# The largest weight over all partitions found by TensorE and VectorE instead of GpSimd, with another order of VectorE's work in the prologue

## The chip, the cores and the metric

The kernel runs on one core of a Trainium2 chip. The metric is the device time of one execution in microseconds (us), the median of several. Five engines take part, each with its own instruction stream, and they meet only at semaphores: TensorE (PE in the profile), VectorE (DVE), ScalarE (ACT), GpSimd (POOL) and SyncE (SP, which here only starts DMAs).

## The reference

The program is one graph-attention layer followed by one mixture-of-experts layer, over 4096 rows of width 256.

```python
def _L0_gnn_ref(neuron_states, adjacency, Wq, Wk, Wv):
    q = neuron_states @ Wq.T
    k = neuron_states @ Wk.T
    v = neuron_states @ Wv.T
    mask = adjacency.T
    scores = jnp.where(mask, q @ k.T, NEG)
    attn = jax.nn.softmax(scores, axis=1)
    attn = jnp.where(mask, attn, 0.0)
    return attn @ v
...
    x = x + _L0_gnn_ref(_layernorm(x, axis=-1), adj, L0_gnn_Wq, L0_gnn_Wk, L0_gnn_Wv)
    x = x + _L0_ffn_ref(_layernorm(x, axis=-1)[None], ...)[0]   # 8 experts, the best 2 per row
```

## The kernel before

Every product of the reference is made from fp16 pairs: a number is split into a high part and a low part, and three of the four products are added. So that the weights fit into fp16, they are first scaled by a power of two, which comes from the largest absolute value of the weights. The product of the query and key weights is formed first (`M`, eight fp32 matmuls into `ps_a`, L768), and the scale of `M` and that of the value weights `wv_sb` are found at run time.

**The prologue** works on the 4096 rows in `GROUPS` = 8 groups of four tiles of 128 rows. For each group i:
- VectorE takes mean and variance (`statistics(i)`, L1264 and L1268);
- GpSimd takes the inverse root of the variance (`first_norm(i)`, L621 and L623);
- VectorE normalises into `xn` (L1295, four instructions);
- ScalarE makes the high part `xn_w[0]` (L1070);
- GpSimd makes the low part `xn_w[1]` (L636, `s_xlo`);
- TensorE transposes both (`transposes(i)`, L783);
- ScalarE copies them to `kT` (L1073, L1075);
- TensorE multiplies the group before with the value weights (`values(i - 1)`, L800);
- ScalarE and VectorE evict the result (L1081, L1323).

Buffers `xn` and `xn_w` have two places each, so group i may use its place when group i - 2 has left it. After group 7 come the first queries (`queries(0, ...)`, L809), and then the first scores (L834).

**The weights' scale** is found in between. VectorE reduces `ps_a` and `wv_sb` along the free axis to one number for each partition (L1304, L1307, `s_amax`). GpSimd takes the maximum over the 128 partitions (L642, `s_amax_all`). VectorE makes the scales of it with five small instructions (`weight_scales()`, L1278 to L1282, `s_scale`). ScalarE waits for `s_scale` before it makes the weights' high parts (L1063, L1065), and these stand in its program ahead of the high part of group 1. VectorE then makes the weights' low parts (L1313, L1317).

All orders are written out by hand: each engine's program is a plain loop over the groups, with these extra steps at i = 0 or i = 1. SyncE starts the loads of x and of the weights first, then the adjacency (L480), and last eight long fills of `ys_d` with zeros (L490).

**The rest** is attention (16 blocks of 256 queries by 8 groups of keys, TensorE's L834 and L861), with the routing of rows to experts worked in, and then the experts (L940 to L1001).

Of the kernel before, what the change touches and what calls it, by code (L numbers as in the profile page):

```python
# [10 lines left out]
ALU = mybir.AluOpType  # L11
ACT = mybir.ActivationFunctionType
AX = mybir.AxisListType
RMAX = bass.bass_isa.ReduceOp.max

P = 128
EPS = 1e-5
# [59 lines left out]
def layer(nc, x, adj, wq, wk, wv_t, gate_t, weights, x1_d, xs_d, ys_d, out, kept, REGION, WIDES, NARROWS):  # L77
# [9 lines left out]
    GROUPS = TILES // KT  # L87
# [46 lines left out]
    with ctx:  # L134
        def sb(name, shape, dt):
            return place_1.enter_context(nc.sbuf_tensor(name, shape, dt))
# [4 lines left out]
        def sem(name):  # L141
            return ctx.enter_context(nc.semaphore(name))
# [5 lines left out]
        ps_a, ps_b = ps_misc[:, 0, :], ps_misc[:, 1, :]  # L148
# [11 lines left out]
        ident = sb("ident", [P, P], fp32)  # L160
        ident16 = kept["ident16"]
        ones = sb("ones", [P, P], fp32)
# [50 lines left out]
        def early(width, dt=fp32):  # L213
            words = width if dt == fp32 else width // 2
            piece = flat[:, taken[0]:taken[0] + words]
            taken[0] += words
            return piece if dt == fp32 else piece.bitcast(dt)
# [10 lines left out]
        var = early(TILES)  # L228
        rstd = early(TILES)
        amax = early(2)  # L230
        amax_all = early(2)
        assert taken[0] <= SLOTS * GW


# [21 lines left out]
        def col(i):  # L256
            return scales[:, i:i + 1]
# [18 lines left out]
        s_chain = sem("s_chain")  # L276
        s_m_ps = sem("s_m_ps")
        s_amax = sem("s_amax")
        s_amax_all = sem("s_amax_all")
        s_scale = sem("s_scale")  # L280
        s_whi = sem("s_whi")
# [299 lines left out]
        def _(pool):  # L581
# [43 lines left out]
            def first_norm(i):  # L625
                cut = slice(i * KT, (i + 1) * KT)
                inverse_root(rstd[:, cut], mv[:, cut, 1], var[:, cut], s_mv, s_var, s_rstd, i + 1)

            first_norm(0)
            for i in range(GROUPS):  # L630

                pool.wait_ge(s_xn, i + 1)
                pool.wait_ge(s_xhi, i + 1)
                if i >= 2:
                    pool.wait_ge(s_tr, i - 1)
                pool.tensor_tensor(xn_w[1][:, i % 2, :, :], xn[:, i % 2, :, :], xn_w[0][:, i % 2, :, :], ALU.subtract  # L636
                                   ).then_inc(s_xlo, 1)
                if i == 0:
                    first_norm(1)

                    pool.wait_ge(s_amax, 2)
                    pool.partition_all_reduce(amax_all, amax, P, RMAX).then_inc(s_amax_all, 1)  # L642
                if i + 2 < GROUPS:
                    first_norm(i + 2)

# [117 lines left out]
        def _(pe):  # L763

            pe.wait_ge(s_w, 48)
            for c in range(DC):
                for k in range(DC):
                    last = pe.matmul(ps_a[:, c * D:(c + 1) * D], wq_sb[:, k, c * P:(c + 1) * P], wk_sb[:, k, :],  # L768
                                     start=(k == 0), stop=(k == DC - 1))
# [3 lines left out]
            def transposes(i):  # L773

                pe.wait_ge(s_xhi, i + 1)
                pe.wait_ge(s_xlo, i + 1)
                if i >= 2:
                    pe.wait_ge(s_khi, i - 1)
                    pe.wait_ge(s_klo, i - 1)
                for h in range(2):  # L780
                    for c in range(DC):
                        for s in range(KT):
                            last = pe.transpose(tr_ps[i % 2][h][:, c, s * P:(s + 1) * P],  # L783
                                                xn_w[h][:, i % 2, s, c * P:(c + 1) * P], ident16[:, :])
                last.then_inc(s_tr, 1)
# [18 lines left out]
            def queries(b, bank):  # L804

                terms = [(k, a, w) for k in range(DC) for a, w in TERMS]
                for c in range(DC):
                    for i, (k, a, w) in enumerate(terms):
                        last = pe.matmul(bank[:, c * QB:(c + 1) * QB], m_w[w][:, k, c * P:(c + 1) * P],  # L809
                                         kT[a][:, k, b * QB:(b + 1) * QB],  # L810
                                         start=(i == 0), stop=(i == len(terms) - 1))
                last.then_inc(s_q_ps, 1)

            for i in range(GROUPS + 1):
                if i < GROUPS:
                    transposes(i)
                if i == GROUPS:
                    pe.wait_ge(s_khi, GROUPS - 1)
                    pe.wait_ge(s_klo, GROUPS - 1)
                    queries(0, first_q)  # L820
                if i >= 1:
                    values(i - 1)
# [429 lines left out]
        def _(dve):  # L1252
            chain = [0]

            def link(ins):

                chain[0] += 1
                ins.then_inc(s_chain, 1)
                dve.wait_ge(s_chain, chain[0])

            def statistics(i):
                dve.wait_ge(s_x_load[i], 16)
                for t in range(i * KT, (i + 1) * KT):
                    last = dve.bn_stats(stats[:, t, :], x_all[:, t, :])  # L1264
                last.then_inc(s_stats, 1)
                dve.wait_ge(s_stats, i + 1)
                for t in range(i * KT, (i + 1) * KT):
                    last = dve.bn_aggr(mv[:, t, :], stats[:, t, :])  # L1268
                last.then_inc(s_mv, 1)
# [5 lines left out]

            def weight_scales():

                link(dve.tensor_scalar(amax, amax_all, 2.0 ** -100, None, ALU.max))  # L1278
                link(dve.tensor_single_scalar(amax.bitcast(u32), amax.bitcast(u32), 0x7F800000, ALU.bitwise_and))
                link(dve.tensor_scalar(scales[:, INV_M:INV_V + 1], amax, 2.0 ** -8, None, ALU.mult))  # L1280
                link(dve.reciprocal(scales[:, S_M:S_V + 1], scales[:, INV_M:INV_V + 1]))
                dve.tensor_scalar(scales[:, EXP_SCALE:OUT_SCALE + 1], scales[:, INV_M:INV_V + 1], 4.0, None, ALU.mult  # L1282
                                  ).then_inc(s_scale, 1)
                dve.wait_ge(s_scale, 1)

            statistics(0)
            for i in range(GROUPS + 3):
                if i < GROUPS:
                    dve.wait_ge(s_rstd, i + 1)
                    if i >= 2:  # L1290
                        dve.wait_ge(s_xhi, i - 1)
                        dve.wait_ge(s_xlo, i - 1)
                    for s in range(KT):
                        t = i * KT + s
                        last = dve.tensor_scalar(xn[:, i % 2, s, :], x_all[:, t, :], mv[:, t, 0:1], rstd[:, t:t + 1],  # L1295
                                                 ALU.subtract, ALU.mult)
                    last.then_inc(s_xn, 1)
                if i == 0:
                    statistics(1)
                if i + 2 < GROUPS:  # L1300
                    statistics(i + 2)
                if i == 0:
                    dve.wait_ge(s_m_ps, 1)
                    dve.tensor_reduce(amax[:, 0:1], ps_a, axis=AX.X, op=ALU.max,  # L1304
                                      apply_absolute_value=True).then_inc(s_amax, 1)
                    dve.wait_ge(s_w, 48)
                    dve.tensor_reduce(amax[:, 1:2], wv_sb.rearrange("p c d -> p (c d)"), axis=AX.X, op=ALU.max,  # L1307
                                      apply_absolute_value=True).then_inc(s_amax, 1)
                    dve.wait_ge(s_amax_all, 1)
                    weight_scales()  # L1310
                if i == 1:
                    dve.wait_ge(s_whi, 1)
                    dve.scalar_tensor_tensor(m_w[1][:, :, :].rearrange("p c d -> p (c d)"), ps_a, col(S_M),  # L1313
                                             m_w[0][:, :, :].rearrange("p c d -> p (c d)"), ALU.mult, ALU.subtract
                                             ).then_inc(s_wlo, 1)
                    dve.wait_ge(s_whi, 2)
                    dve.scalar_tensor_tensor(wv_w[1], wv_sb, col(S_V), wv_w[0], ALU.mult, ALU.subtract  # L1317
                                             ).then_inc(s_wlo, 1)
                if i == GROUPS + 2:
                    query_low(0, 0, first_q)  # L1320
                if i >= 3:
                    dve.wait_ge(s_vhi, i - 2)
                    dve.scalar_tensor_tensor(val[1][:, (i - 3) * KT:(i - 2) * KT, 0:D], v_ps[(i - 3) % 2], 0.25,  # L1323
                                             val[0][:, (i - 3) * KT:(i - 2) * KT, 0:D],
                                             ALU.mult, ALU.subtract).then_inc(s_vlo, 1)
# [477 lines left out]
```

## Time and profile before

| | |
|---|---|
| median of 3 executions | 1264.25 us (1263.06 to 1264.38) |
| the profiled execution | 1262.93 us, of which the span of instructions is 1260.8 us |
| granted TensorE clock, mean over the span | 0.983 |
| TensorE busy | 1190.0 us (94%) |
| VectorE busy | 936.2 us (74%) |
| ScalarE busy | 681.3 us (54%) |
| GpSimd busy | 463.6 us (37%) |

The span is counted from the first instruction's start. The busy shares are means over the prologue, the attention and the experts together, which have different limits; the change lies in the first 70 us only, so that stretch has to be read by itself, instruction by instruction.

### The profile page before, as it was taken

The numbers are of one execution on the slowest core, as the hardware profiler recorded it, in microseconds if no ns is written. First come the engines' busy times: TensorE is split into PE (matmuls) and PEld (weight loads), VectorE is DVE, ScalarE is ACT, GpSimd is POOL, SyncE is SP. The second block draws the span as 40 slices with busy tenths as digits, with TensorE's granted clock in tenths as the row PEclk, the third lists the DMA queues.
The fourth block names the chain that finished last, engine by engine and source line by source line (L and its number), as shares of the span: only waits on it lengthen the run. The fifth ranks groups of instructions, "written<-read, shape, count | busy, mean of one in ns | idle before, by whom it ended". The sixth has DMA issues, their size and how long they took to land. (4 is left out here: it accounts for less than half of the span.)

```text
span 1260.8 us, 29132 instructions
## 1 busy us (share of the span) xinstructions
PE 1190.0 (94%) x10676; PEld 1014.0 (80%) x10676; DVE 936.2 (74%) x1720; ACT 681.3 (54%) x1074; POOL 463.6 (37%) x376
## 2 busy tenths in 40 slices
PE   1899999999999999999999988869999999999996
PEld 1788888888888888888888877658888888866664
DVE  4879999999999999999999998673333553344442
ACT  2746566666666666566666657434434334444552
POOL 3600004203303311320330234789989500560486
PEclk7999999999999999999999999999999999999998
DMA  9601022022121212220220113637655224561478
GB/s 312 226 14 56 9 52 77 23 64 69 41 63 52 61 43 52 63 68 26 70 83 11 36 43 102 163 109 183 176 148 143 68 77 102 122 110 39 77 140 188
DMA packets 159222, 112.27 MB, mean 89 GB/s; under 512 B 70768, under 2 KB 152944, under 8 KB 159088
## 3 DMA queue, kind: packets, MB, share of 16 engines
q1 hardware_dynamic: 133008, 64.92, 19.9%
q0 software_dynamic: 16256, 36.19, 11.7%
q10 hardware_dynamic: 9824, 9.31, 2.3%
q8 instruction: 93, 1.52, 0.5%
q14 instruction: 41, 0.34, 0.1%
HBM read 59.85 MB, written 37.03 MB: 77 GB/s over the span
## 5 line engine op out<-in xcount | busy, mean ns | idle before, releaser
L861 PE MATMUL ps_out<-val_hi,p_hi 128*128 128x257 f16 x1024 | 282.3, 276 | 5.2 <-DVE x_io L1349 4.1
L861 PE MATMUL ps_out<-val_hi,p_lo 128*128 128x257 f16 x1024 | 280.1, 274 | 0.0
L834 PE MATMUL ps_scores<-qT_hi,kT_lo 128*128 128x256 f16 x1024 | 279.1, 273 | 0.0
L834 PE MATMUL ps_scores<-qT_lo,kT_hi 128*128 128x256 f16 x1024 | 279.1, 273 | 0.0
L834 PE MATMUL ps_scores<-qT_hi,kT_hi 128*128 128x256 f16 x1024 | 279.0, 272 | 0.0
L861 PE MATMUL ps_out<-val_lo,p_hi 128*128 128x256 f16 x1024 | 278.6, 272 | 0.0
L1639 DVE SCALAR_TENSOR_TENSOR ps_ab<-act_a,ps_ab 128x256 f32<-128x256 f32 x213 | 91.3, 429 | 241.4 <-ACT act_a L1189 241.2
L1138 ACT ACTIVATE e_sb<-t_sb,scales 128x1024 f32<-128x1024 f32 x128 | 146.9, 1148 | 170.9 <-DVE t_sb L1484 170.8
L940 PE MATMUL ps_ab<-xs_both,w_both 128*128 128x256 f16 x1800 | 222.9, 274 | 2.1 <-issue 1.3
L621 POOL TENSOR_SCALAR rstd<-mv 128x2 f32<-128x2 f32 x16 | 14.8, 922 | 557.1 <-DVE mv L1362 557.1
L1189 ACT ACTIVATE act_a<-ps_ab 128x256 f32<-128x256 f32 x213 | 81.8, 384 | 226.4 <-PE ps_ab L940 182.0
L940 PEld LDWEIGHTS ps_ab<-xs_both,w_both 128*128 (+1 forms) x1800 | 177.0, 98 | 23.9 <-issue 1.6
L1091 ACT ACTIVATE mask<-stage 128x1024 bf16<-128x1024 uint8 x128 | 135.1, 1055 | 74.5 <-DVE t_sb L1503 66.5
L1503 DVE TENSOR_TENSOR t_sb<-ps_scores,mask 128x1024 f32<-128x1024 f32 x128 | 155.4, 1214 | 4.7 <-PE ps_scores L834 3.7
L1484 DVE TENSOR_TENSOR t_sb<-t_sb,m_row 128x1024 f32<-128x1024 f32 x128 | 155.5, 1215 | 0.2 <-issue 0.2
L1493 DVE TENSOR_TENSOR p_lo<-e_sb,p_hi 128x1024 f16<-128x1024 f32 x128 | 155.7, 1216 | 0.0
L1142 ACT ACTIVATE p_hi<-t_sb,scales 128x1024 f16<-128x1024 f32 x128 | 145.1, 1133 | 0.0
L960 PE MATMUL ps_y<-w_both,h_t 128*128 (+1 forms) x900 | 123.9, 274 | 12.1 <-DVE h_t L1644 7.4
L1454 DVE TENSOR_TENSOR run_max<-run_max,t_sb 128x1024 f32<-128x1024 f32 x96 | 116.6, 1215 | 1.0
L861 PEld LDWEIGHTS ps_out<-val_hi,p_hi 128*128 128x128 f16 x1024 | 99.7, 97 | 21.4 <-DVE x_io L1349 7.2
L861 PEld LDWEIGHTS ps_out<-val_lo,p_hi 128*128 128x128 f16 x1024 | 101.3, 99 | 14.7
L861 PEld LDWEIGHTS ps_out<-val_hi,p_lo 128*128 128x128 f16 x1024 | 99.0, 97 | 15.1
(234 smaller groups left out, 1848.7 us busy)
## 6 DMA issues: line engine op xcount, KB each, us to landing
stage<-in_w_t POOLq DMA_DIRECT2D x24, 768.0 KB, 5.5
stage<-in_adj SPq DMA_DIRECT2D x64, 256.0 KB, 2.8
ys_d<-zero SPq DMA_DIRECT2D x7, 1152.0 KB, 11.8
ys_d<-y_sb ACTq DMA_DIRECT2D x25, 256.0 KB
t_sb<-in_x SPq DMA_DIRECT2D x8, 512.0 KB, 8.0
x_io<-in_x SPq DMA_DIRECT2D x16, 256.0 KB, 3.5
x_d<-x_io SPq DMA_DIRECT2D x16, 256.0 KB, 2.2
ys_d<-y_sb ACTq DMA_DIRECT2D x21, 128.0 KB
```

Of the source, the lines that this page charges most:

```text
L834: last = pe.matmul(ps_s[n % 2][:, s, :], kT[a][:, c, kt * P:(kt + 1) * P], q_t[w][:, r, c, :], start=(i == 0), stop=(i == len(terms) - 1))
L861: last = pe.matmul(ps_o[q][:, 0:width], (p_hi, p_lo)[a][:, slot, s * QB + q * P:s * QB + (q + 1) * P], val[w][:, kt, 0:width], start=(g == ...
L940: last = pe.matmul(ps_ab[hc % BU][:, i, :], w_13[w][:, bass.ds(e, 1), c, hc // CH, at:at + P].rearrange("p e n -> p (e n)"), xs_both[:, b ...
L960: last = pe.matmul(ps_y[q][:, 0:D], h_w[a][:, hc % BU, q * P:(q + 1) * P], w_2[w][:, bass.ds(e, 1), hc, :].rearrange("p e n -> p (e n)"), ...
L1091: act.activation(mask[:, n % 2, :].rearrange("p (s q) -> p s q", s=KT), adj_sb[:, g, :, h * QB:(h + 1) * QB], ACT.Copy, scale=BIG, bias=-B ...
L1138: act.activation(e_sb[:, (n - SUB_LAG) % 2, :], t_sb[:, slot, :], ACT.Exp, scale=col(EXP_SCALE)).then_inc(s_exp, 1)
L1142: act.activation(p_hi[:, (n - SUB_LAG) % RING, :], t_sb[:, slot, :], ACT.Exp, scale=col(EXP_SCALE)).then_inc(s_phi, 1)
L1454: dve.tensor_tensor(run_max[:, :], before, t_sb[:, n, :], ALU.max).then_inc(s_max, 1)
L1484: dve.tensor_tensor(part, part, row, ALU.subtract).then_inc(s_sub, 1)
L1493: dve.tensor_tensor(p_lo[:, (n - LO_LAG) % RING, :], e_sb[:, (n - LO_LAG) % 2, :], p_hi[:, (n - LO_LAG) % RING, :], ALU.subtract).then_inc ...
L1503: dve.tensor_tensor(t_sb[:, n, :], ps_s[n % 2][:, :, :].rearrange("p s q -> p (s q)"), mask[:, n % 2, :], ALU.add).then_inc(s_evac, 1)
L1639: dve.scalar_tensor_tensor(ps_ab[bank][:, 1, :], act_a[:, k % BU, :], H_SCALE, ps_ab[bank][:, 1, :], ALU.mult, ALU.mult).then_inc(s_hid, 1)
```

## The change

The maximum over partitions leaves GpSimd. TensorE transposes the 128 by 2 table `amax` into 2 rows of 128 (`ps_b`, L817 of the new file); VectorE reduces each row to one number (L1323) and multiplies it into a 2 by 2 identity (L1325); TensorE multiplies a 2 by 128 block of ones with that, which puts both numbers on all 128 partitions (L819); and VectorE reads them from PSUM as it makes the scales (L1288). On VectorE the order changes too: the two reductions along the free axis now come before `statistics(2)`, and the scales are made after the normalisation of group 1 and before `statistics(3)`.

```diff
@@ GpSimd, loop over the groups
                 if i == 0:
                     first_norm(1)
-
-                    pool.wait_ge(s_amax, 2)
-                    pool.partition_all_reduce(amax_all, amax, P, RMAX).then_inc(s_amax_all, 1)
                 if i + 2 < GROUPS:
                     first_norm(i + 2)
@@ TensorE
+            def largest_weights():
+
+                pe.wait_ge(s_amax, 2)
+                pe.transpose(ps_b[0:2, 0:P], amax, ident[:, :]).then_inc(s_amax_t, 1)
+                pe.wait_ge(s_amax_diag, 1)
+                pe.matmul(ps_b[:, P:P + 2], ones[0:2, :], amax_diag[0:2, :], start=True, stop=True
+                          ).then_inc(s_amax_all, 1)
+
             for i in range(GROUPS + 1):
                 if i < GROUPS:
                     transposes(i)
+                if i == 0:
+                    largest_weights()
@@ VectorE
-                link(dve.tensor_scalar(amax, amax_all, 2.0 ** -100, None, ALU.max))
+                link(dve.tensor_scalar(amax, ps_b[:, P:P + 2], 2.0 ** -100, None, ALU.max))
@@ VectorE, loop over the groups, after the normalisation of group i
+                if i == 1:
+                    dve.wait_ge(s_amax_all, 1)
+                    weight_scales()
                 if i == 0:
                     statistics(1)
-                if i + 2 < GROUPS:
-                    statistics(i + 2)
-                if i == 0:
                     dve.wait_ge(s_m_ps, 1)
                     dve.tensor_reduce(amax[:, 0:1], ps_a, axis=AX.X, op=ALU.max,
                                       apply_absolute_value=True).then_inc(s_amax, 1)
                     dve.wait_ge(s_w, 48)
                     dve.tensor_reduce(amax[:, 1:2], wv_sb.rearrange("p c d -> p (c d)"), axis=AX.X, op=ALU.max,
                                       apply_absolute_value=True).then_inc(s_amax, 1)
-                    dve.wait_ge(s_amax_all, 1)
-                    weight_scales()
+                if i + 2 < GROUPS:
+                    statistics(i + 2)
+                if i == 0:
+                    dve.wait_ge(s_amax_t, 1)
+                    dve.tensor_reduce(amax_row[0:2, :], ps_b[0:2, 0:P], axis=AX.X, op=ALU.max).then_inc(s_amax_row, 1)
+                    dve.wait_ge(s_amax_row, 1)
+                    dve.tensor_scalar(amax_diag[0:2, :], ident[0:2, 0:2], amax_row[0:2, 0:1], None, ALU.mult
+                                      ).then_inc(s_amax_diag, 1)
```

On GpSimd, from `first_norm(1)` to `first_norm(3)`, the program before reads as follows. All the names are pieces of `t_sb`; L621 and L623 are `first_norm`, L636 is the low part of group 1, and rows named ISA are instructions of GpSimd's own, two of them without operands.

```order
L621 TENSOR_SCALAR t_sb<-t_sb 128x4 [waits s_mv,s_const]
L623 TENSOR_TENSOR t_sb<-t_sb,powers 128x4 [waits s_var]
L642 ISA
L642 ISA t_sb<-t_sb 128x2 [waits s_amax]
L621 ISA
L621 TENSOR_SCALAR t_sb<-t_sb 128x4 [waits s_mv,s_const]
L623 TENSOR_TENSOR t_sb<-t_sb,powers 128x4 [waits s_var]
L636 TENSOR_TENSOR t_sb<-t_sb 128x1024 [waits s_xhi,s_xn]
```

The same place of the changed program (L624, L626 and L639 are L621, L623 and L636 of before):

```order
L624 TENSOR_SCALAR t_sb<-t_sb 128x4 [waits s_mv,s_const]
L626 TENSOR_TENSOR t_sb<-t_sb,powers 128x4 [waits s_var]
L624 TENSOR_SCALAR t_sb<-t_sb 128x4 [waits s_mv,s_const]
L626 TENSOR_TENSOR t_sb<-t_sb,powers 128x4 [waits s_var]
L639 TENSOR_TENSOR t_sb<-t_sb 128x1024 [waits s_xhi,s_xn]
```

All three ISA rows are gone, the two without operands with the one that reduced.

On VectorE, from `statistics(2)` to the second half of `statistics(3)`, before (L1264 and L1268 are `statistics`, L1304 and L1307 the reductions, L1278 to L1282 the scales, L1295 the normalisation of group 1):

```order
L1264 BN_STATS t_sb<-t_sb 128x6 [waits s_x_load2]
L1268 BN_AGGR t_sb<-t_sb 128x2 [waits s_stats]
L1304 TENSOR_REDUCE t_sb<-ps_misc 128x1 [waits s_m_ps]
L1307 TENSOR_REDUCE t_sb<-t_sb 128x1 [waits s_w]
L1278 TENSOR_SCALAR t_sb<-t_sb 128x2 [waits s_amax_all]
L1281 RECIPROCAL scales<-scales 128x2 [waits s_chain]
L1282 TENSOR_SCALAR scales<-scales 128x2 [waits s_chain]
L1295 TENSOR_SCALAR t_sb<-t_sb 128x256 [waits s_rstd,s_scale]
L1264 BN_STATS t_sb<-t_sb 128x6 [waits s_x_load3]
```

And in the changed program, from the reductions on (ten lines further down the file, so that L1274 is L1264, L1305 is L1295, L1288 to L1292 are the scales, and L1323 and L1325 are new):

```order
L1314 TENSOR_REDUCE t_sb<-ps_misc 128x1 [waits s_m_ps]
L1317 TENSOR_REDUCE t_sb<-t_sb 128x1 [waits s_w]
L1274 BN_STATS t_sb<-t_sb 128x6 [waits s_x_load2]
L1278 BN_AGGR t_sb<-t_sb 128x2 [waits s_stats]
L1323 TENSOR_REDUCE t_sb<-ps_misc 2x1 [waits s_amax_t]
L1325 TENSOR_SCALAR t_sb<-ident,t_sb 2x2 [waits s_amax_row]
L1305 TENSOR_SCALAR t_sb<-t_sb 128x256 [waits s_rstd]
L1288 TENSOR_SCALAR t_sb<-ps_misc 128x2 [waits s_amax_all]
L1292 TENSOR_SCALAR scales<-scales 128x2 [waits s_chain]
L1274 BN_STATS t_sb<-t_sb 128x6 [waits s_x_load3,s_scale]
```

The reductions moved ahead of `statistics(2)`, and the normalisation of group 1 moved ahead of the scales.

## Rows read from the trace of the kernel before

**Rows 1.** The page's head: span, and busy time of each engine.

```profile
span 1260.8 us, 29132 instructions
PE 1190.0 (94%) x10676; PEld 1014.0 (80%) x10676; DVE 936.2 (74%) x1720; ACT 681.3 (54%) x1074; POOL 463.6 (37%) x376
```

**Rows 2.** Busy time in one stretch of the attention: PE, PEld, DVE, ACT, POOL, clock, DMA.

```profile
160.00:260.00 100.00, 100.00 (x930) 88.38 (x929) 95.80 (x145) 63.30 (x72) 24.48 (x20) 1.00 0.21 57
```

**Rows 3.** Timeline of GpSimd: start, duration, instruction, idle before it and its releaser.

```profile
10.93 2.12 POOL L636 TENSOR_TENSOR t_sb<-t_sb 128x1024 f16<-128x1024 f32 x1 [2.65 <-ACT t_sb L1070]
...
13.42 1.01 POOL L623 TENSOR_TENSOR t_sb<-t_sb,powers 128x4 f32<-128x4 f32 x1
20.11 0.37 POOL L642 PARTITION_ALL_REDUCE t_sb<-t_sb  x1 [5.68 <-issue]
29.15 0.19 POOL L621 TENSOR_SCALAR t_sb<-t_sb 128x4 f32<-128x4 f32 x1 [8.66 <-issue]
...
30.47 2.12 POOL L636 TENSOR_TENSOR t_sb<-t_sb 128x1024 f16<-128x1024 f32 x1
...
32.95 1.01 POOL L623 TENSOR_TENSOR t_sb<-t_sb,powers 128x4 f32<-128x4 f32 x1
```

**Rows 4.** Timeline of VectorE in the same stretch.

```profile
11.34 1.37 DVE L1264 BATCH_NORM_STATS2 t_sb<-t_sb 128x6 f32<-128x256 f32 x4
...
13.04 0.66 DVE L1304 TENSOR_REDUCE t_sb<-ps_misc 128x1 f32<-128x512 f32 x1
13.62 0.68 DVE L1307 TENSOR_REDUCE t_sb<-t_sb 128x1 f32<-128x512 f32 x1
20.52 0.17 DVE L1278 TENSOR_SCALAR t_sb<-t_sb 128x2 f32<-128x2 f32 x1 [6.22 <-POOL t_sb L642]
...
21.53 1.38 DVE L1295 TENSOR_SCALAR t_sb<-t_sb 128x256 f32<-128x256 f32 x4
...
24.56 0.72 DVE L1313 SCALAR_TENSOR_TENSOR m_lo<-ps_misc,scales,m_hi 128x512 f16<-128x512 f32 x1
25.20 0.74 DVE L1317 SCALAR_TENSOR_TENSOR t_sb<-t_sb,scales 128x512 f16<-128x512 f32 x1
30.52 3.19 DVE L1295 TENSOR_SCALAR t_sb<-t_sb 128x256 f32<-128x256 f32 x4 [4.58 <-POOL t_sb L623]
```

**Rows 5.** Timeline of ScalarE, from the first high part to the first eviction.

```profile
9.73 1.06 ACT L1070 ACTIVATE t_sb<-t_sb 128x1024 f16<-128x1024 f32 x1 [7.63 <-DVE t_sb L1295]
21.53 0.69 ACT L1063 ACTIVATE m_hi<-ps_misc,scales 128x512 f16<-128x512 f32 x1 [10.74 <-DVE scales L1282]
...
22.95 1.06 ACT L1070 ACTIVATE t_sb<-t_sb 128x1024 f16<-128x1024 f32 x1
...
38.20 1.02 ACT L1081 ACTIVATE val_hi<-ps_misc 128x1024 f16<-128x1024 f32 x1 [1.57 <-PE ps_misc L800]
```

**Rows 6.** Timeline of TensorE: weights' product, transposes of groups 0 and 1, first scores.

```profile
8.69 3.78 PE L768 MATMUL ps_misc<-t_sb 128*128 128x256 f32 x8 [8.69 <-DMA t_sb<-in_wv_t]
13.20 1.05 PE L783 MATMUL ps_scores<-ident,t_sb 128*128 128x128 f16 x16 [0.73 <-POOL t_sb L636]
32.73 1.86 PE L783 MATMUL ps_scores<-ident,t_sb 128*128 128x128 f16 x16 [18.48 <-POOL t_sb L636]
...
67.61 0.27 PE L834 MATMUL ps_scores<-qT_hi,kT_hi 128*128 128x256 f16 x1
```

**Rows 7.** TensorE in two stretches: length, busy time, granted clock, DMA share, GB/s.

```profile
16.00:18.00 2.00, 0.00 (x0) 0.50 1.16 306
...
32.00:34.00 2.00, 1.26 (x13) 0.50 1.09 387
```

**Rows 8.** TensorE's fp32 transposes in the attention: busy us, mean ns, idle before.

```profile
L842 PE MATMUL ps_misc<-ident,block_max 128*128 128x128 f32 x32 | 7.2, 308 | 4.2 <-DVE block_max L1515 4.2
```

**Rows 9.** Adjacency loads: SyncE's issue in the timeline, and issue to landing.

```profile
11.92 8.60 SPq L480 DMA_DIRECT2D stage<-in_adj  x8
```

```profile
stage<-in_adj SPq DMA_DIRECT2D x8, 256.0 KB, 5.9
```

More of the change, by code:

```diff
@@ L13 @@
 AX = mybir.AxisListType
-RMAX = bass.bass_isa.ReduceOp.max
 P = 128
@@ L230, in layer @@
         amax = early(2)
-        amax_all = early(2)
+        amax_row = early(1)
+        amax_diag = early(2)
         assert taken[0] <= SLOTS * GW
@@ L278, in layer @@
         s_amax = sem("s_amax")
+        s_amax_t = sem("s_amax_t")
+        s_amax_row = sem("s_amax_row")
+        s_amax_diag = sem("s_amax_diag")
         s_amax_all = sem("s_amax_all")
```

## The prediction

> **What bounds the kernel now.** I read the page's head first: TensorE is busy 94% of the span [rows 1]. Then the table of stretches: from 160 to 260 us TensorE is busy all 100 us at full granted clock, VectorE 95.80 us [rows 2]. The attention is TensorE's. Nothing of the change lies there, so a gain or loss in the prologue reaches the end one for one, unless the prologue waits for something that comes at a fixed time. The prologue ends, for this purpose, with the first scores at 67.61 us [rows 6].
>
> Next the four timelines of the first 70 us. TensorE ends the transposes of group 0 at 13.20 + 1.05 = 14.25 us and starts those of group 1 at 32.73, after 18.48 us idle, released by GpSimd's low part of group 1, L636 [rows 6]. That one started at 30.47, and in front of it GpSimd shows two holes, both put down to "issue", which is no wait that the profile shows: 5.68 us ahead of the reduction over partitions at 20.11, and 8.66 us between it and the next small instruction at 29.15; the reduction itself took 0.37 us [rows 3]. The reader is to see that an instruction of 0.37 us stands in a stretch of 29.15 - 14.43 = 14.7 us, in which GpSimd does nothing else. VectorE's two inputs to it were ready at 13.62 + 0.68 = 14.30 us [rows 4], so the first hole is not a wait for data: GpSimd's previous instruction ended at 14.43. ScalarE waited 10.74 us for the scales and started the weights' high parts at 21.53 [rows 5]. VectorE then waited again, 4.58 us, for GpSimd's inverse root of group 2 [rows 4].
>
> **What is removed.** The reduction and both holes. That the holes go with it is read from the order of instructions: the two operand-less ISA rows beside the reduction, one ahead and one behind, exist only in the program before. The GPSIMD Engine Reference of the Trainium skill (2.1, Instruction dispatch) says that the first call of a freshly loaded GpSimd kernel pays about 6 us of code load that no instruction of the profile shows. The first hole of 5.68 us agrees with that [rows 3]; the second is longer and stands in front of an ordinary instruction.
>
> **What is added, and the new chain, step by step.** I follow the engines to the new start of GpSimd's L636 of group 1, since all later groups hang on it.
>
> 1. Reductions along the free axis. They now stand right behind `statistics(1)`, which ends where `statistics(2)` began, at about 11.34 us, and wait for the weights' product, which ends at 8.69 + 3.78 = 12.47 [rows 4, 6]. With 0.13 us for the hand-over (ScalarE's high part ended at 10.79, GpSimd started at 10.93 [rows 3, 5]) they start at 12.6 and take 14.30 - 13.04 = 1.26 us: done at 13.86.
> 2. `statistics(2)` took 13.04 - 11.34 = 1.70 us: 13.8 to 15.5. TensorE meanwhile finishes the transposes of group 0 at 14.25 and transposes `amax`. No such instruction stands in the trace with 2 columns; the nearest is the 128x128 fp32 transpose of 308 ns [rows 8], which bounds it from above as nothing bounds it from below. Either way it ends before 15.0, under `statistics(2)`, and costs nothing. Without that cover it would cost its 0.3 us and a hand-over.
> 3. The row reduction (2 partitions, 128 elements) has 0.17 us (a tiny operation) and 0.66 us (128x512 from PSUM) as its bounds [rows 4]; I take 0.3. The 2x2 multiply is a tiny one, 0.2 with its semaphore. Done at 16.0; with bounds, 15.9 to 16.4.
> 4. The spreading matmul runs on TensorE, 0.3 us by [rows 8] with a weight load and a hand-over each way, ready by 16.6. It is covered by VectorE's normalisation of group 1, 16.0 to 17.3 (1.38 us, of which the last 0.08 overlaps the next) [rows 4]. That normalisation ran alone before; now GpSimd's inverse root of group 2 runs beside it (`statistics(2)` ends at 15.5, so about 15.6 to 16.9). Does that slow it? VectorE's normalisation of group 2, beside GpSimd's long L636, took 3.19 us instead of 1.38; L636 ended at 32.59 and the normalisation 1.12 us later, with the inverse root of 32.95 beside it for its last part [rows 3, 4]. So the long instruction holds it up, and the small one doesn't. I take 0; if it held, it would add at most 0.9.
> 5. The scales took 21.53 - 20.52 = 1.01 us [rows 4]: 17.3 to 18.3. Reading PSUM instead of SBUF is worth under 0.1.
> 6. ScalarE: from the scales to the end of group 1's high part it took 22.95 + 1.06 - 21.53 = 2.48 us [rows 5]: 18.3 to 20.8.
> 7. GpSimd: its inverse root of group 2 is long done. L636 of group 1 starts at 20.9, where it started at 30.47. **The shift is 9.55 us.**
>
> Is anything late next? VectorE, behind the scales, does `statistics(3)` (1.7, to 20.0) and the weights' low parts (25.94 - 24.56 = 1.38, to 21.4), then the normalisation of group 2, at 21.4 against GpSimd's 20.9. Before, both began at the same time, 30.52 and 30.47 [rows 3, 4]; since the normalisation in any case can't get on until L636 is over (at 23.0 now), and ends 1.12 us after it, the 0.5 us is covered. So from here every engine stands as it did, 9.55 us earlier. `statistics(3)` to `(7)` need x, issued ahead of the adjacency, whose last issue ends at 11.92 + 8.60 = 20.52 and lands 5.9 us later, at 26.4 [rows 9]; the first mask is needed at about 58. On TensorE, `transposes(1)` stands behind the two new instructions, but these are over at 16.6 and it starts at 23.1. On SyncE nothing moves.
>
> TensorE's clock: granted 0.50 (1.2 of 2.4 GHz) already in 16 to 18 us, after it stopped at 14.25, and still 0.50 when group 1's transposes came [rows 6, 7]. In the new kernel its last work ends at 16.6, and the next starts 6.5 us later, so I expect the half clock again and the same slow start.
>
> **Sum.** 1262.93 - 9.55 = 1253.4 us against the profiled execution. The median of the three runs is 1.32 us above that execution, so 1264.25 - 9.55 = 1254.7 us, and this is the forecast. Its own range: the terms of 3 and 4 move it by -0.1 to +1.3, the clock by up to -1.6 (rival B), the runs of before spread over 1.3 us, and VectorE's meetings with L636 in the six later groups may fall out differently by 1 us either way: 1252.4 to 1257.2.
>
> **Rivals.**
>
> A. *The second hole stays.* The 8.66 us is not tied to the reduction but is something that GpSimd must do once before its third inverse root. For it: the profile names no cause. Against it: the operand-less row ahead of L621 is gone. Price: hole from 14.4 to 23.1, inverse root to 24.4, L636 of group 1 at 24.4 instead of 30.47: a gain of 6.1 us, 1258.2 us. The page quoted above is on this side: one code load of some 6 us would explain only the first hole.
>
> B. *TensorE comes back warm.* The two small instructions keep the clock up. Then the slow start goes. ScalarE waited 1.57 us for the first values at 38.20 [rows 5]; that is the most that can be had, since its other inputs come from VectorE and GpSimd. At the most 1254.7 - 1.6 = 1253.1 us. Against it: the clock fell within 2 us of the last work before, and now 6.5 us pass.
>
> C. *Gained and not kept.* The first scores wait for something fixed. Only the adjacency could be it, and it has over 30 us of room (26.4 against 58); it would have to land at 67.6 to take all. 1264 us, no change.
>
> D. *Slower.* GpSimd's code loads move instead of going: the indirect DMAs that scatter the rows, in the routing of each block, now pay the holes, 5.68 + 8.66 = 14.3 us, at their first use or at each. While the attention runs, GpSimd is busy 24.48 of 100 us [rows 2] and would hide it; behind the last block the experts wait for the routing, and there it would count. It decides if it falls on that last scatter: +14.3 - 9.55 = +4.8, 1269.0 us; the break-even is 9.55 us. Against it: the scatters stand in both programs behind the same instructions, with no operand-less row ahead of them in either.
>
> E. *The change doesn't do what it says.* Both holes are GpSimd's own and stay, and only the 0.37 us goes. Then L636 of group 1 starts where it did, less 0.4 us, and the new chain on TensorE and VectorE, some 1 us (0.3 + 0.3 + 0.2 + 0.3, steps 2 to 4), is hidden under the holes: 1263.9 us, no change; if it isn't hidden, 1265.3. Against it stand the ISA rows again. The GPSIMD Engine Reference of the Trainium skill (4, When to use GPSIMD) calls a cross-partition reduce something that GpSimd is the only option for. By that rule the detour would be the loss of 1 us; the trace prices the reduction with its surroundings at 14.7 us [rows 3] and does not agree.
>
> **How the numbers follow.** Forecast 0.80, A 0.06, B 0.06, C 0.03, D 0.03, E 0.02. Faster by over 0.2% (2.5 us, about what a measurement of this kernel can tell from no change) in the forecast, A and B: 0.92. Same: C and E, 0.05. Slower: 0.03. Range: the forecast's own with B inside it, stretched to A: 1252.0 to 1258.4.
>
> **What would show it.** In the profile after: no reduction on GpSimd and no idle of several us between its inverse roots of groups 1 and 2 (A if there is); the inverse root of group 2 at about 15.6; VectorE's scales at 17.3, ScalarE's weights at 18.3; L636 of group 1 at 20.9; TensorE's transposes of group 1 at 23.1, at half clock (B if not); first scores at 58.1; span about 1251.3. The prediction is wrong if GpSimd's hole stands somewhere else, or if the first scores come at 58 and the span is not 9 to 10 us shorter.

## The result, and the profile after

The changed kernel took 1255.02 us in the median of four executions (1254.27 to 1256.19) against 1264.32 us (1263.06 to 1264.55) for the kernel before. The ratio is 0.9932, with a 95% interval of 0.9917 to 0.9948: faster by 6.6 to 10.5 us. The two profiled executions took 1254.76 and 1262.93 us, 8.17 us apart; the profiles have to explain this smaller number. Forecast was 1254.7 us, by a shift of 9.55 us.

The page's head. It answers to [rows 1]:

```profile
span 1252.9 us, 29135 instructions
PE 1193.2 (95%) x10679; PEld 1015.5 (81%) x10679; DVE 937.2 (75%) x1722; ACT 681.0 (54%) x1074; POOL 464.2 (37%) x375
```

GpSimd's timeline, to be held against [rows 3] (L624 and L626 are the inverse root, L639 is the low part):

```profile
13.40 1.01 POOL L626 TENSOR_TENSOR t_sb<-t_sb,powers 128x4 f32<-128x4 f32 x1
15.59 0.19 POOL L624 TENSOR_SCALAR t_sb<-t_sb 128x4 f32<-128x4 f32 x1 [1.18 <-DVE t_sb L1278]
15.87 1.30 POOL L626 TENSOR_TENSOR t_sb<-t_sb,powers 128x4 f32<-128x4 f32 x1
20.42 2.71 POOL L639 TENSOR_TENSOR t_sb<-t_sb 128x1024 f16<-128x1024 f32 x1 [3.25 <-ACT t_sb L1080]
```

The reduction and both its holes are gone, and what idle time is left there (1.18 and 3.25 us) has a releaser by name: GpSimd now waits for data. The low part of group 1 starts at 20.42 instead of 30.47 us. It took 2.71 instead of 2.12 us, so it ended at 23.13 instead of 32.59: 9.46 us earlier.

VectorE, against [rows 4]:

```profile
12.42 0.69 DVE L1314 TENSOR_REDUCE t_sb<-ps_misc 128x1 f32<-128x512 f32 x1 [1.01 <-PE ps_misc L768]
...
15.35 0.25 DVE L1323 TENSOR_REDUCE t_sb<-ps_misc 2x1 f32<-2x128 f32 x1
15.63 0.22 DVE L1325 TENSOR_SCALAR t_sb<-ident,t_sb 2x2 f32<-2x2 f32 x1
15.77 1.36 DVE L1305 TENSOR_SCALAR t_sb<-t_sb 128x256 f32<-128x256 f32 x4
17.06 0.14 DVE L1288 TENSOR_SCALAR t_sb<-ps_misc 128x2 f32<-128x2 f32 x1
...
20.41 0.74 DVE L1333 SCALAR_TENSOR_TENSOR t_sb<-t_sb,scales 128x512 f16<-128x512 f32 x1
21.07 3.18 DVE L1305 TENSOR_SCALAR t_sb<-t_sb 128x256 f32<-128x256 f32 x4
```

The row reduction and the 2 by 2 product took 0.25 and 0.22 us and stand without idle time between their neighbours. ScalarE, against [rows 5]:

```profile
18.04 0.69 ACT L1073 ACTIVATE m_hi<-ps_misc,scales 128x512 f16<-128x512 f32 x1 [7.26 <-DVE scales L1292]
...
19.24 1.04 ACT L1080 ACTIVATE t_sb<-t_sb 128x1024 f16<-128x1024 f32 x1
...
29.88 1.02 ACT L1091 ACTIVATE val_hi<-ps_misc 128x1024 f16<-128x1024 f32 x1 [2.71 <-PE ps_misc L800]
```

The reader is to see two things here. Group 1's normalisation ended at 15.77 + 1.36 = 17.13, but ScalarE has the weights ahead of it in its program, and took it up only at 19.24. And the first eviction of values waited 2.71 us for TensorE, where it waited 1.57 before. TensorE shows why, against [rows 6]; L817 and L819 are the two new instructions, the last two L783 rows the transposes of groups 1 and 2:

```profile
14.08 0.27 PE L817 MATMUL ps_misc<-ident,t_sb 128*2 128x128 f32 x1
15.90 0.58 PE L819 MATMUL ps_misc<-t_sb,ones 2*128 2x2 f32 x2 [1.55 <-DVE t_sb L1325]
23.28 1.86 PE L783 MATMUL ps_scores<-ident,t_sb 128*128 128x128 f16 x16 [6.80 <-POOL t_sb L639]
...
29.68 1.06 PE L783 MATMUL ps_scores<-ident,t_sb 128*128 128x128 f16 x16
...
59.28 0.27 PE L844 MATMUL ps_scores<-qT_hi,kT_hi 128*128 128x256 f16 x1
```

The same transposes of group 2 in the kernel before:

```profile
38.00 1.06 PE L783 MATMUL ps_scores<-ident,t_sb 128*128 128x128 f16 x16
```

Group 1's transposes start 9.45 us earlier than before. Group 2's stand at 29.68 us, right behind the values of group 0; before they stood at 38.00. That is 8.32 us earlier, and the first scores are 67.61 - 59.28 = 8.33 us earlier. So 1.13 us were lost between the two sets of transposes, in which TensorE has a fixed amount of work and no idle time. The granted clock, after and then before (columns as in [rows 7]):

```profile
26.00:28.00 2.00, 2.00 (x11) 0.50 1.08 385
28.00:30.00 2.00, 2.00 (x17) 0.68 1.09 385
```

```profile
35.00:36.00 1.00, 1.00 (x7) 0.50 1.09 386
36.00:37.00 1.00, 1.00 (x9) 0.80 1.08 386
37.00:38.00 1.00, 1.00 (x11) 1.00 1.09 387
```

After, the clock is back at about 29.3 us (0.68 means 0.36 of the last stretch at full clock), 6.0 us after the restart at 23.28; before, it was back at about 36.4, 3.7 us after the restart at 32.73. More of the values of group 0 ran at 1.2 GHz.

How much each slow start held TensorE up is read from GpSimd's low part of group 2, which the transposes of group 2 need; after, then before:

```profile
25.47 2.13 POOL L639 TENSOR_TENSOR t_sb<-t_sb 128x1024 f16<-128x1024 f32 x1 [0.97 <-issue]
```

```profile
34.93 2.13 POOL L636 TENSOR_TENSOR t_sb<-t_sb 128x1024 f16<-128x1024 f32 x1 [0.97 <-issue]
```

After, these data were ready at 27.60 and TensorE came at 29.68, 2.08 us later. Before, they were ready at 37.06 and TensorE came at 38.00, 0.94 us later. GpSimd still had 34.93 - 25.47 = 9.46 us of shift here, so the loss begins at TensorE, and the difference of the two delays, 1.14 us, is all of it.

### The profile page after: what moved, and what is told of

Its sections match the earlier page's. It is cut to its first block and busy times, and to the rows that moved or that the text cites. A ratio compares the mean times of both kernels' runs of the same rounds, so it can differ in the third digit from the quotient of the medians.

```text
span 1252.9 us, 29135 instructions
## 1 busy us (share of the span) xinstructions
PE 1193.2 (95%) x10679; PEld 1015.5 (81%) x10679; DVE 937.2 (75%) x1722; ACT 681.0 (54%) x1074; POOL 464.2 (37%) x375
## 5 line engine op out<-in xcount | busy, mean ns | idle before, releaser
L624 POOL TENSOR_SCALAR rstd<-mv 128x2 f32<-128x2 f32 x16 | 14.7, 921 | 557.4 <-DVE mv L1378 557.4
L871 PEld LDWEIGHTS ps_out<-val_lo,p_hi 128*128 128x128 f16 x1024 | 101.4, 99 | 14.8
L871 PEld LDWEIGHTS ps_out<-val_hi,p_lo 128*128 128x128 f16 x1024 | 99.1, 97 | 15.2
```

The lines of the kernel that those rows point to most:

```text
L871: last = pe.matmul(ps_o[q][:, 0:width], (p_hi, p_lo)[a][:, slot, s * QB + q * P:s * QB + (q + 1) * P], val[w][:, kt, 0:width], start=(g == ...
```

## Experiments

All were timed against the kernel before on the same chip, whose median was 1263.36 us for the first four and 1263.37 for the last four.

**1. The reduction on TensorE, VectorE's order as before.** The edit to the changed kernel, VectorE's loop:

```diff
-                if i == 1:
-                    dve.wait_ge(s_amax_all, 1)
-                    weight_scales()
                 if i == 0:
                     statistics(1)
+                if i + 2 < GROUPS:
+                    statistics(i + 2)
+                if i == 0:
                     ... # the two reductions along the free axis
-                if i + 2 < GROUPS:
-                    statistics(i + 2)
-                if i == 0:
                     ... # row reduction and 2 by 2 product
+                    dve.wait_ge(s_amax_all, 1)
+                    weight_scales()
```

> One part alone: the maximum over partitions by TensorE and VectorE, but VectorE's order as before (statistics of group 2 first, then the reductions, and the scales ahead of the normalisation of group 1). Theory 1 (the gain is the two holes on GpSimd, and the new order is worth little): GpSimd's low part of group 1 starts between 19.4 and 20.5 us, the scales come at about 16.9, first scores within 1.5 us of 59.28, and the time is 1253 to 1256 us. Rival (the new order is needed for the gain, since VectorE now waits for TensorE twice with nothing to do): low part of group 1 at 22 us or later and over 1257 us.

Measured: 1252.07 us (1251.55 to 1252.84), ratio 0.9904 (0.9888 to 0.9919). That is below the range expected, and the first scores lay 1.80 us from those of the changed kernel, where 1.5 at most was expected. VectorE first, then ScalarE and GpSimd:

```profile
14.66 0.28 DVE L1320 TENSOR_REDUCE t_sb<-ps_misc 2x1 f32<-2x128 f32 x1 [0.36 <-PE ps_misc L817]
14.98 0.22 DVE L1322 TENSOR_SCALAR t_sb<-ident,t_sb 2x2 f32<-2x2 f32 x1
15.67 0.16 DVE L1288 TENSOR_SCALAR t_sb<-ps_misc 128x2 f32<-128x2 f32 x1 [0.47 <-PE ps_misc L819]
...
20.34 1.62 DVE L1332 SCALAR_TENSOR_TENSOR t_sb<-t_sb,scales 128x512 f16<-128x512 f32 x1
```

```profile
16.67 0.69 ACT L1073 ACTIVATE m_hi<-ps_misc,scales 128x512 f16<-128x512 f32 x1 [5.88 <-DVE scales L1292]
...
18.09 1.06 ACT L1080 ACTIVATE t_sb<-t_sb 128x1024 f16<-128x1024 f32 x1
```

```profile
19.29 2.12 POOL L639 TENSOR_TENSOR t_sb<-t_sb 128x1024 f16<-128x1024 f32 x1 [3.49 <-ACT t_sb L1080]
```

VectorE does wait twice for TensorE, but for 0.36 and 0.47 us only, and has the scales at 16.67 instead of 18.04 us. The weights' high parts and group 1's normalisation then run side by side, on two engines, and GpSimd starts its low part 1.13 us earlier and is not held up in it. The first scores came at 57.48 us, 1.80 us earlier than with the new order. The engine change alone gives the whole gain, and the new order takes some of it back: the executions of the two kernels, 1251.55 to 1252.84 and 1254.27 to 1256.19 us, don't overlap.

**2. The new order, the reduction left on GpSimd.** The edit to the kernel before:

```diff
+                if i == 1:
+                    dve.wait_ge(s_amax_all, 1)
+                    weight_scales()
                 if i == 0:
                     statistics(1)
+                    ... # the two reductions along the free axis
                 if i + 2 < GROUPS:
                     statistics(i + 2)
-                if i == 0:
-                    ... # the two reductions along the free axis
-                    dve.wait_ge(s_amax_all, 1)
-                    weight_scales()
```

> The other part alone: VectorE's new order, with the reduction over partitions left on GpSimd. Theory 1 (GpSimd's holes set the time): both holes stay, the low part of group 1 starts at 30.5 us as before, 1264 us, no change. Rival (the scales' place on VectorE is a part of the gain): the reduction or the low part of group 1 comes at least 1 us earlier, and the time is 1263 us or less.

Measured: 1263.59 us, ratio 1.000 (0.9991 to 1.0009). GpSimd:

```profile
20.87 0.37 POOL L642 PARTITION_ALL_REDUCE t_sb<-t_sb  x1 [6.29 <-issue]
29.34 0.19 POOL L621 TENSOR_SCALAR t_sb<-t_sb 128x4 f32<-128x4 f32 x1 [8.10 <-issue]
...
30.66 2.12 POOL L636 TENSOR_TENSOR t_sb<-t_sb 128x1024 f16<-128x1024 f32 x1
```

Alone the order changes nothing that can be measured: the holes are there, the low part of group 1 starts at 30.66, and the time is that of the kernel before.

**3. A reduction that nobody uses, at the old place.** It reads a constant table, and its result goes nowhere:

```diff
                 if i == 0:
                     first_norm(1)
+                    pool.partition_all_reduce(unused[:, :], powers[:, 0:2], P, RMAX).then_inc(s_unused, 1)
                 if i + 2 < GROUPS:
                     first_norm(i + 2)
```

> The changed kernel, with a reduction over partitions of a constant table put back on GpSimd at the old place; its result is used by nobody, and it waits for nothing. Theory 1 (the cost is GpSimd's time around the reduction, not the wait for its result): holes of about 5.7 and 8.7 us return, the low part of group 1 starts at about 29.5 to 30.5 us, and 8 to 10 us of the gain are lost: 1263 to 1265 us. Rival (what was gained is the earlier scales, 18.04 in place of 21.53): under 4 us lost, below 1259 us.

Measured: 1263.85 us, ratio 1.000 (0.9991 to 1.0009). The whole gain is gone, and the low part of group 1 starts at 30.91, somewhat later than expected. GpSimd:

```profile
20.75 0.75 POOL L646 PARTITION_ALL_REDUCE unused<-powers  x1 [6.30 <-DVE t_sb L1282]
29.60 0.19 POOL L627 TENSOR_SCALAR t_sb<-t_sb 128x4 f32<-128x4 f32 x1 [8.10 <-issue]
```

The scales stood ready at 18.15 us in this run, as early as in the changed kernel (the first VectorE instruction behind them starts there). So early scales by themselves were worth nothing; the cost is GpSimd's time around the reduction. The releaser that the first row names is one by inference only: the instruction waits for nothing of VectorE, and L1282 had ended at 15.54. The idle time is the hole again.

**4. The same, where GpSimd is idle.** The line stands behind the loop over the groups instead of in it.

> The same unused reduction, put behind GpSimd's last instruction of the prologue, where GpSimd is idle for 90 us. Theory 1: the holes are there in the profile but hidden; same time as the changed kernel, 1255 us within 1. Rival (code loads slow the indirect DMAs or something later on GpSimd): 1257 us or more.

Measured: 1255.11 us (1253.93 to 1255.85), ratio 0.9927 (0.9914 to 0.9941), as the changed kernel. GpSimd:

```profile
49.29 2.13 POOL L642 TENSOR_TENSOR t_sb<-t_sb 128x1024 f16<-128x1024 f32 x1 [2.02 <-issue]
56.97 0.37 POOL L648 PARTITION_ALL_REDUCE unused<-powers  x1 [5.55 <-issue]
145.63 0.98 POOL L627 TENSOR_SCALAR rstd<-mv 128x2 f32<-128x2 f32 x1 [88.29 <-DVE mv L1382]
```

The hole ahead of the reduction is there (5.55 us). Behind it stand 88 us in which GpSimd had nothing to do, so a hole there can't be seen and costs nothing. It is the place that makes the price.

**5. The changed kernel with TensorE kept busy in its gap.** The added matmuls compute nothing that is used:

```diff
+            def keep_warm(n):
+                for _ in range(n):
+                    pe.matmul(ps_out[:, 1, 0:P], ones16[:, :], ident16[:, :], start=True, stop=True)
...
                 pe.transpose(ps_b[0:2, 0:P], amax, ident[:, :]).then_inc(s_amax_t, 1)
+                keep_warm(20)
                 pe.wait_ge(s_amax_diag, 1)
                 pe.matmul(ps_b[:, P:P + 2], ones[0:2, :], amax_diag[0:2, :], start=True, stop=True
                           ).then_inc(s_amax_all, 1)
+                keep_warm(100)
```

> The changed kernel with TensorE kept busy in its gap: 20 matmuls of 128 columns behind the transposed table and 100 behind the spreading matmul, into PSUM that nobody reads yet. They compute nothing that is used. Theory 1 (what was lost of the predicted 9.5 us is the clock, at half for 5.9 us after the restart where it was 3.7 before): granted clock 1.00 at the transposes of group 1, which take 1.05 us in place of 1.86; the transposes of group 2 at about 27.0 in place of 29.68, first scores 1.1 to 2.7 us earlier than 59.28, time 1252 to 1254 us. Rival (the loss is VectorE and GpSimd meeting differently in the later groups): first scores within 0.5 us of 59.28.

Measured: 1252.29 us (1250.37 to 1254.4), ratio 0.9916 (0.9903 to 0.993). TensorE, timeline and one stretch:

```profile
23.25 1.05 PE L783 MATMUL ps_scores<-ident,t_sb 128*128 128x128 f16 x16 [1.31 <-POOL t_sb L639]
27.66 1.05 PE L783 MATMUL ps_scores<-ident,t_sb 128*128 128x128 f16 x16 [0.75 <-issue]
```

```profile
20.00:22.00 2.00, 1.94 (x35) 1.00 1.21 294
```

The granted clock was 1.00, 2.4 GHz, over the whole of 14 to 30 us. Group 1's transposes start where they did (23.25), but group 2's come 2.02 us earlier, and the first scores at 57.20, 2.08 us earlier. Group 2's transposes were expected at 27.0 and came at 27.66, since now they wait for GpSimd: its low part of group 2 started at 25.44, took 2.12 us and so ended at 27.56. GpSimd's low part of group 1 still started at 20.39 and took 2.71 us, so the chain up to TensorE was the same. The rival, a different meeting of VectorE and GpSimd in the later groups, would have left the first scores where they were. The medians, 2.7 us apart, agree with 2.1 us within the spread of the executions; the two profiled executions differ by 4.4 us, and what gave this one the rest is not shown.

**6. The same with VectorE's old order**, 10 and 90 matmuls added to the kernel of experiment 1.

> The same with VectorE's old order (the kernel that had its first scores at 57.48), 10 and 90 matmuls. Theory 1: another 1 to 2.5 us earlier, first scores at 55 to 56.5, 1250 to 1251 us. Rival: no change from 1252 us.

Measured: 1250.2 us (1248.7 to 1251.87), ratio 0.9901 (0.9886 to 0.9916); first scores at 56.38, 1.10 us earlier than in experiment 1, at the weak end of what was expected. The medians are 1.9 us apart. Here, too, GpSimd is what group 2's transposes wait for: its low part ended at 24.61 + 2.12 = 26.73 and they started at 26.83.

**7. ScalarE takes group 1 before the weights.** The edit to the changed kernel:

```diff
             for i in range(GROUPS + 2):
-                if i == 1:
-                    ... # wait for the scales, high parts of the weights
                 if i < GROUPS:
                     ...
                     act.activation(xn_w[0][:, i % 2, :, :], xn[:, i % 2, :, :], ACT.Copy).then_inc(s_xhi, 1)
+                if i == 1:
+                    ... # wait for the scales, high parts of the weights
```

> The changed kernel, with ScalarE's high part of group 1 moved ahead of the weights' high parts, which wait for the scales. Theory 2 (the new order of VectorE has the normalisation of group 1 ready at 17.06 us, but ScalarE stands at the weights until 18.04 and takes group 1 only at 19.24, so the order delays the weights and gains nothing): GpSimd's low part of group 1 now starts at about 18.2 in place of 20.42, first scores at 56 to 57.5, 1250 to 1252 us. Rival (the scales are what limits, the order of ScalarE is worth nothing): the low part of group 1 is early but the values of group 0 wait for the weights, first scores at 59, 1255 us.

Measured: 1251.12 us (1250.08 to 1252.4), ratio 0.9901 (0.9886 to 0.9916). ScalarE, then GpSimd:

```profile
17.21 1.06 ACT L1075 ACTIVATE t_sb<-t_sb 128x1024 f16<-128x1024 f32 x1 [6.43 <-DVE t_sb L1305]
18.17 0.67 ACT L1078 ACTIVATE m_hi<-ps_misc,scales 128x512 f16<-128x512 f32 x1
```

```profile
18.40 2.13 POOL L639 TENSOR_TENSOR t_sb<-t_sb 128x1024 f16<-128x1024 f32 x1 [1.19 <-ACT t_sb L1075]
```

ScalarE does group 1 while VectorE makes the scales, and loses 0.13 us on the weights for it. The first scores came at 56.62, 2.66 us earlier than in the changed kernel. So VectorE's new order is of use only if ScalarE's order follows it: with both, the first scores come 0.86 us earlier than in experiment 1, which has neither. The times of these two, 1251.12 and 1252.07 us, can't tell them apart, since their executions overlap.

**8. Both**, the kernel of experiment 7 with 20 and 60 matmuls.

> The kernel of the run before this one with TensorE kept busy, 20 and 60 matmuls. Theories 1 and 2 together: the earliest first scores of all, 54.5 to 56, and 1249 to 1250.5 us. If the clock is worth nothing there, the same as without the matmuls.

Measured: 1250.06 us (1247.44 to 1252.42), ratio 0.9895 (0.9881 to 0.9909); first scores at 55.33, the earliest of all. By its time it can't be told from experiments 6 and 7, whose intervals overlap with its own; it is faster than both kernels of the comparison, the changed one by 1255.02 - 1250.06 = 5.0 us in the medians.

## Why the prediction was right, and where it missed

**What bounds it: right.** Experiments 3 and 4 show it from both sides. A reduction at the old place, with its holes, costs all of the gain, though the scales are early; the same reduction where GpSimd is idle costs nothing. Experiment 2 shows that the order has no part in the gain.

**The holes go with the reduction: right.** All three ISA rows left the program and both holes left the profile. Rival A is out: GpSimd's inverse root of group 2 started at 15.59, where 15.6 was forecast. The runs give a better account of the holes than one trace did. The stretch from GpSimd's instruction before to the one after is 14.7, 14.8 and 15.2 us in the three kernels with the reduction there, and of this the first hole is 5.68 to 6.30 and the second 8.10 to 8.66 us. The GPSIMD Engine Reference of the Trainium skill (2.1, Instruction dispatch) says that the first call to a freshly loaded kernel pays about 6 us more; the first hole agrees with that in size. What fills either hole is not shown by any run, nor whether a second reduction would pay them again: each kernel has one.

**The new chain, steps 1 to 7: right within 0.5 us each.** The reductions started at 12.42 (forecast 12.6), the normalisation of group 1 at 15.77 (16.0), the scales at 17.06 (17.3), the weights at 18.04 (18.3), L639 at 20.42 (20.9). ScalarE needed 2.24 us from the scales to the end of group 1's high part, not 2.48, since the normalisation was already done; before, it ended at 22.91 and ScalarE had to wait for it. The end of L639 was forecast at 23.0 and was 23.13, but by two errors that cancelled: it started 0.5 us early and took 0.59 us longer than 2.12, beside VectorE's low part of the value weights, which began 0.01 us before it. I had looked at what GpSimd does to VectorE and not at the reverse. The small inverse root, too, took 1.30 instead of 1.01 us beside the normalisation, while the normalisation took 1.36 us, no longer than the 1.38 before: I had asked whether the inverse root slows VectorE, rightly answered no, and not asked the other way. It had 3 us to spare.

**"From here every engine stands as it did, 9.55 us earlier": this step missed.** The low part's end was 9.46 us earlier, the first scores 8.33: they came at 59.28, where 58.1 was forecast, and the span was 1252.9 us, where 1251.3 was. I had forecast the half clock at the restart, and it came (1.86 us for the transposes, as before). But "the same slow start" was not the same: the full clock came back 6.0 us after the restart, not 3.7, and that cost 1.13 us. Experiment 5 isolates it: with the clock kept up, TensorE's next transposes come 2.02 us earlier and the first scores 2.08. By that run, and by GpSimd's row of group 2, the slow start of the changed kernel costs 2.1 us in all, where that of the kernel before cost 0.9. The clock didn't stay up, so rival B is out; but its size, at most 1.6 us, had been taken from the wait in the trace before, which held only the shorter slow start. The forecast's own range names this term, but its lower bound of 1252.4 is reached without it: 1254.7 less 0.1, less the 1.2 by which the lowest of the runs before lay below their median, less 1.0.

**One for one to the end: nearly.** The experts' first matmul came at 787.1 instead of 794.8 us, 7.7 us earlier, and the span is 7.9 us shorter. Of 8.33 us some 0.4 to 0.6 were not kept, and that asks for no cause: from the first scores to the end of the span it is 1193.2 us before and 1193.6 after, and in the eight profiles of the experiments 1190.5 to 1194.5.

**The sum.** The trace has 8.33 us at the first scores and 7.9 in the span, and the two profiled executions are 8.17 us apart, 1.4 us less than forecast. The medians of four differ by 9.3 us, which happens to lie closer to the 9.55. The interval, 6.6 to 10.5 us, holds both. That the median came within 0.3 us of the forecast is in part luck: the total time doesn't show the missed step, the profile does.

**What was not priced.** I took VectorE's order as part of one chain, and never worked out the kernel with the old order. It can be done with the same rows: reductions done at 14.30, 1.6 us of detour exposed, scales done at 16.9, low part at 19.4. Experiment 1 found 16.67 and 19.29. The new order hides the detour behind 3 us of other VectorE work (`statistics(2)` and the normalisation of group 1), and so has the scales ready later (18.04) than the exposed detour does (16.67).

**The other rivals.** C, D and E are out by the result. D's loads that move to the scatters show nowhere: GpSimd's first scatters stand as far apart as before, and experiment 4, which puts a reduction between them and the prologue, is not slower. The GPSIMD Engine Reference of the Trainium skill (4, When to use GPSIMD) calls GpSimd the only option for a cross-partition reduce. For a maximum of two numbers for each partition this case doesn't agree: TensorE and VectorE needed 0.27 + 0.25 + 0.22 + 0.58 = 1.3 us of work.

## What to carry to other kernels

Here the holes put down to "issue" belonged to the one rare GpSimd instruction that stood between them. So price such an instruction by the distance between its neighbours, not by its own row, and take it off GpSimd or put it where GpSimd is idle. Hiding a short detour behind other work is a loss if that work is longer than the detour and another engine waits for the detour's result; work out both orders before choosing, and the order of the engine that waits as well. When a stall is removed ahead of a restart of TensorE, the slow start behind it need not keep its length: read the granted clock there again.

## What the runs showed of the hardware

**GpSimd stood longer behind the reduction over partitions than ahead of it:** 8.66, 8.10 and 8.10 us behind it against 5.68, 6.29 and 6.30 ahead of it, in the kernel before and experiments 2 and 3.

**The clock came back after different times.** Restarts at 32.73, 23.28, 21.55 and 20.68 us (before, after, experiments 1 and 7) saw the full clock at about 36.4, 29.3, 27.4 and 26.6: after 3.7, 6.0, 5.9 and 5.9 us, with the same work in each. What makes the first one shorter stays open; TensorE's idle time ahead of it was the longest, 18.48 us. In experiment 5, where TensorE was busy up to 1.31 us before its transposes, it stayed at full clock.

**VectorE and GpSimd held each other up in both directions, and in this pair the first to start was spared.** In the changed kernel VectorE's L1333 (two tensors in SBUF) began at 20.41 and took its 0.74 us, GpSimd's L639 began at 20.42 and took 2.71 instead of 2.12. In experiment 1 GpSimd began first, at 19.29, and took 2.12, and VectorE's same instruction took 1.62. Not every overlap costs: the inverse root at 23.49 in the changed kernel took 1.01 us with the normalisation of group 2 beside it, whose last three instructions took their usual 0.40 us each. The GPSIMD Engine Reference of the Trainium skill (1, Specifications) says that GpSimd's SBUF interfaces are shared with VectorE, with contention from VectorE instructions that have two SBUF inputs; the rows of L1333 agree.
